# Attention and a feed-forward layer with rebuilt weights on eight cores: weights issued in portions behind each group's maxima, and residuals added by identity matmuls

## The chip, the cores and the metric

One Trainium2 chip, all eight cores, one launch and no exchange between the cores. The metric is the device time of the slowest core in microseconds, lower is better. Engines: PE (TensorE), DVE (VectorE), ACT (ScalarE), POOL (GpSimd), SP (SyncE, here only the issue of DMAs).

## What is computed

x is 4 sequences of 512 tokens by 512. 32 heads of 16 columns share 8 key and value groups (4 heads a group). All is f32, and the weights of queries and keys are large (factor 8), so scores need exact maxima and more than bf16.

```python
# attention, causal, with rotary embedding; x: (4, 512, 512)
q, k, v = x @ Wq.T, x @ Wk.T, x @ Wv.T
attn = softmax(where(causal, rope(q) @ rope(k).T / 4, min))
x = layernorm(x + (attn @ v) @ Wo.T)
# feed-forward, inner size 1792; each weight is rebuilt from two arrays
def W(w, base):
    d = w - base
    return base + mean(abs(d)) * sign(d)
h = silu(x @ W(w1, b1).T) * (x @ W(w3, b3).T)
x = layernorm(x + h @ W(w2, b2).T)
```

The mean of abs(d) is over a whole weight, so no element of a rebuilt weight is known before all of it has been read.

## The kernel before, in words

Two cores share a sequence: each owns 256 of the 512 queries (every second one), computes keys and values of all 512, and rebuilds all of the feed-forward weights for itself. Every instruction is placed by hand on its engine, in a fixed order, with semaphores between engines; nothing is scheduled by a tool.

**Weights.** Three weights make 21 chunks (`3 * NC`, NC = 7) of 128 partitions by 1024 f32: 0 to 6 are the gate's, 7 to 13 the up weights, 14 to 20 the down weights. Each needs two transfers on SP's queue: the base to a place of its own (`load_base`, L224), and w to one of five ring buffers (`load_ring`, L227), which waits for the sign and the absolute sum of the chunk five back. POOL subtracts (`diff`, L267), ACT writes the sign as int8 and for some chunks the sum of absolute values (`sign_abs`, L311), DVE sums the others (`abs_sum`, L457; `ABS_ON_VECTOR`). `CHUNKS_AT` (L54) says at which stage of the attention which chunks' sign and sum stand. When all 14 chunks of the first two weights are summed, `sums`, a matmul with ones (`mean`, L792) and `coefficients` give the mean, and DVE rebuilds chunk by chunk (`make`, L551). ACT writes its high part (`high`, L401), DVE or POOL the low part (`low`): the feed-forward products are three matmuls each (`three`, L858) of high and low parts.

**Attention.** The loop over stages `st` is written out on every engine (L378, L559, L800): eleven stages for eight groups. In stage st, PE does the first scores of group st (`pass1`, six units), DVE takes their maxima with the mask (`maximum`, L504), PE turns the maxima (`turn_max`, L725), DVE splits them into two bf16 rows in the one buffer mT (`copy_max`, L515) and ACT sends these 4 KB as two further rows of the queries (`send_max`, L374, a DMA on ACT's queue). With them the scores of group st - 2 come out of PE with the maximum taken off (`pass2`, L734, which waits for `max_in` of its group), ACT exponentiates (`exp_unit`), PE multiplies by the values (`pv`), and the result of group st - 3 is turned and normalised (`turn_o`, `normalise`). `copy_max` waits for the landing of the send before, since there is one mT. The output projection (`project_out`, L782) has four parts over woT, the first in stage 8, the others behind the last stage.

**SP's order (L217 to L258).** x turned, rotary tables, Wq; base and ring of chunks 0 to 4; bases 5 and 6; six transfers of query parts (`send_parts`); then, as fast as the ring allows, base and ring of the chunks 5 to 13 (bases two ahead), woT, the rows of x that the residual needs (into y), and chunks 14 to 20. Only the ring's waits pace them.

**Between attention and feed-forward.** DVE adds x to the projection in PSUM (`residual`, L590), takes mean and variance (bn_stats, bn_aggr), POOL raises the variance to -0.5 (`power`, behind all its differences and two low parts in its order), DVE normalises (`norm`, L600), PE turns the result, ACT and DVE split it into XH and XL, and the feed-forward starts with the gate of chunk 0. PE runs `keep_clock` (L648), matmuls whose result nobody reads, `WARM_NORM` = 5 of them before the turn and `WARM_SPLIT` = 5 behind it. The same `residual` and `norm` follow the down products, then SP stores y.

## Time and profile before

| what | us |
| --- | --- |
| median of 3 runs (196.77 to 204.16) | 197.08 |
| the profiled execution | 196.99 |
| its span, core 6, the slowest | 195.2 |
| its other cores | 187.2 to 194.3 |
| granted PE clock, core 6, share of 2.4 GHz | 0.911 |
| busy PE / DVE / ACT / POOL, core 6 | 159.0 / 134.2 / 104.3 / 68.2 |

The span is from the first to the last instruction of a core; the time of an execution has 1.8 us around it here. Rows below name a line of the kernel (L860), an engine and out<-in tiles; "PS" is PSUM, "mT" the turned maxima, "mH" the first step of `copy_max`, "ring" and "base" the weights as loaded, "WH" and "WL" their rebuilt high and low parts. ACTq and SPq are the engines' issue of DMAs. A releaser behind "<-" is what ended the idle time before the instruction. An f32 matmul is recorded twice in some rows (two matmuls, "x4").

### The profile page before, as it was taken

Reading aid. Unit: us, or ns where it says so; the run is one execution under the profiler, and the core shown is the slowest. Engines: PE = TensorE matmul, PEld = TensorE weight load, DVE = VectorE, ACT = ScalarE, POOL = GpSimd, SP = SyncE. Lnnn points to the kernel's source line nnn. Section 1 sums busy time; section 2 is a strip of 40 time slices with the busy share of each in tenths; the row PEclk is TensorE's granted clock in tenths of the full one; section 3 lists DMA queues with packets and bytes.
Section 4 is the critical chain, followed back from the end, with each engine's and each line's share of the span. In section 5 each row is a group of like instructions: output and inputs, shape, how many; then the busy total and the mean of one; then the engine's idle time right before and its main releaser. Section 6 shows DMA issues by size and latency. Waiting matters only on the chain.

```text
span 195.2 us, 2975 instructions; the slowest of 8 cores (187.2 to 195.2 us)
## 1 busy us (share of the span) xinstructions
PE 159.0 (81%) x1100; PEld 116.2 (60%) x1100; DVE 134.2 (69%) x280; ACT 104.3 (53%) x144; POOL 68.2 (35%) x40
## 2 busy tenths in 40 slices
PE   7875998996793998949696930599999999999970
PEld 7733876543341454424444420599999999988850
DVE  4072566799593789827515993394999999999053
ACT  0102056789892748906499990215898744454000
POOL 8104025995485841311934799400000000000011
PEclk9997999999997599975999985579999999999995
DMA  5999997986899430899718900000000000000002
GB/s 135 305 359 298 340 342 242 132 279 225 230 311 306 155 108 0 274 296 347 273 46 302 378 31 2 0 3 0 0 3 0 0 3 0 3 0 3 0 0 107
DMA packets 9376, 28.49 MB, mean 146 GB/s; under 512 B 1424, under 2 KB 2448, under 8 KB 9232
## 3 DMA queue, kind: packets, MB, share of 16 engines
q1 hardware_dynamic: 8352, 27.53, 44.4%
q10 hardware_dynamic: 1008, 0.75, 1.4%
q8 instruction: 9, 0.15, 0.3%
q14 instruction: 7, 0.06, 0.2%
HBM read 26.94 MB, written 0.52 MB: 141 GB/s over the span
## 4 chain that ended last, share of the span: by engine, by line
PE 52%; DMA 26%; POOL 6%; issue 4%; DVE 4%; ACT 3%; SPq 2%; POOLq 0%
DMA Qs<-mT 16%; PE PS L860 10%; PE PS L861 10%; PE PS L862 10%; DMA wqT<-wq 7%; PE PS L691 5%; PE PS L669 4%; DMA ring<-ws 3%; POOL ring L270 3%; PE PS L752 3%; PE PS L716 3%; POOL WL L282 2%; PE PS L677 2%; ACT sg L313 1%; DVE masked L511 1%
## 5 line engine op out<-in xcount | busy, mean ns | idle before, releaser
L270 POOL TENSOR_TENSOR ring<-ring,base 128x1024 f32<-128x1024 f32 x21 | 51.5, 2461 | 42.5 <-DMA ring<-ws 34.3
L511 DVE CUSTOM_DVE_ANT_0 masked<-PS,mk 128x256 bf16<-128x256 f32 (+1 forms) x64 | 33.2, 548 | 7.4 <-PE PS L716 7.2
L860 PE MATMUL PS<-XH,WH 128*128 128x256 f32 x112 | 32.3, 289 | 0.0
L861 PE MATMUL PS<-XL,WH 128*128 128x256 f32 x112 | 32.0, 286 | 0.0
L862 PE MATMUL PS<-XH,WL 128*128 128x256 f32 x112 | 31.9, 285 | 0.0
L556 DVE SCALAR_TENSOR_TENSOR base<-sg,coef,base 128x1024 f32<-128x1024 int8 x21 | 30.8, 1473 | 0.0
L366 ACT ACTIVATE Pt<-PS 128x768 f32<-128x768 f32 (+1 forms) x24 | 20.6, 880 | 15.6 <-PE PS L753 15.0
L276 POOL TENSOR_TENSOR rstd<-var,expo 128x1 f32<-128x1 f32 x4 | 2.5, 634 | 66.6 <-DVE var L598 66.6
L752 PE MATMUL PS<-Qs,Ks 98*128 98x512 bf16 (+2 forms) x48 | 17.1, 398 | 10.5 <-DMA Qs<-mT 7.5
L412 ACT ACTIVATE WH<-base 128x1024 fp32r<-128x1024 f32 x21 | 22.0, 1052 | 4.0 <-DVE base L556 3.9
L584 DVE TENSOR_TENSOR WL<-base,WH 128x1024 fp32r<-128x1024 f32 x19 | 22.9, 1209 | 0.0
L861 PEld LDWEIGHTS PS<-XL,WH 128*128 128x128 f32 x112 | 21.9, 196 | 0.0
L860 PEld LDWEIGHTS PS<-XH,WH 128*128 128x128 f32 x112 | 21.9, 196 | 0.0
L862 PEld LDWEIGHTS PS<-XH,WL 128*128 128x128 f32 x112 | 21.8, 195 | 0.0
L313 ACT ACTIVATE sg<-ring 128x1024 int8<-128x1024 f32 x21 | 21.7, 1046 | 0.0
L716 PE MATMUL PS<-Ks,Qs 96*128 96x256 bf16 (+1 forms) x64 | 20.0, 352 | 1.2 <-ACT Qs L332 0.8
L752 PEld LDWEIGHTS PS<-Qs,Ks 98*128 98x128 bf16 x48 | 5.2, 108 | 16.8 <-issue 10.0
L316 ACT ACTIVATE ring<-ring 128x1024 f32<-128x1024 f32 x14 | 14.8, 1058 | 0.4
L763 PE MATMUL PS<-Pt,V 128*32 128x256 f32 (+3 forms) x256 | 13.4, 318 | 0.0
L691 PE MATMUL PS<-parts,pick 128*96 128x512 bf16 x48 | 12.7, 378 | 0.0
L753 PE MATMUL PS<-idb,mk 128*128 128x128 bf16 (+1 forms) x48 | 12.4, 265 | 0.0
L716 PEld LDWEIGHTS PS<-Ks,Qs 96*128 96x128 bf16 x64 | 5.5, 102 | 10.8 <-issue 6.7
(81 smaller groups left out, 253.4 us busy)
## 6 DMA issues: line engine op xcount, KB each, us to landing
base<-bs SPq DMA_DIRECT2D x21, 512.0 KB, 9.4
ring<-ws SPq DMA_DIRECT2D x21, 512.0 KB, 6.3
xT<-xt SPq DMA_DIRECT2D x2, 512.0 KB, 8.7
wqT<-wq SPq DMA_DIRECT2D x2, 512.0 KB, 12.5
woT<-wo SPq DMA_DIRECT2D x1, 1024.0 KB, 8.6
Qs<-parts SPq DMA_DIRECT2D x6, 128.0 KB, 5.2
y<-x SPq DMA_DIRECT2D x1, 512.0 KB, 10.9
out<-y SPq DMA_DIRECT2D x2, 256.0 KB, 2.0
```

The costliest lines, as they stand in the source:

```text
L270: pool.tensor_tensor(ring[c % RING][:], ring[c % RING][:], base(c), ALU.subtract).then_inc(diff_out, 1)
L313: act.activation(signs(c), ring[c % RING][:], ACT.Sign).then_inc(sign_out, 1)
L412: act.activation(WH[wslot(c)][:], base(c), ACT.Copy).then_inc(w_high, 1)
L511: least = dve.tensor_tensor_reduce(masked[:, n % 2, c], PS[:, n % 2, c], mk1[:, S - keys:S], -1.0, -MASKED, ALU.add, ALU.min, negM[:, g % ...
L556: dve.scalar_tensor_tensor(out=base(c), in0=signs(c), scalar=coef[:, c // NC:c // NC + 1], in1=base(c), op0=ALU.mult, op1=ALU.add).then_in ...
L584: dve.tensor_tensor(WL[wslot(c)][:], base(c), WH[wslot(c)][:].bitcast(F32), ALU.subtract).then_inc(w_low, 1)
L691: last = pe.matmul(PS[0:KROWS, PICK_BANKS[n % 3], :], pick[:, side, part, m, :], parts[side][:, part], start=(part == 0), stop=(part == 2))
L716: last = pe.matmul(bank[:, keys * i:keys * (i + 1)], Qs[0:KROWS, GH * g + h0 + i, P * t:P * (t + 1)], Ks[0:KROWS, g, 0:keys], start=True, ...
L752: pe.matmul(to, Ks[0:MROWS, g, P * t:P * (t + 1)], Qs[0:MROWS, h:h + heads, OWN * t:Q], start=True, stop=False)
L860: pe.matmul(to, sH, mH, start=first, stop=False)
L861: pe.matmul(to, sH, mL, start=False, stop=False)
L862: return pe.matmul(to, sL, mH, start=False, stop=last)
```

## The change

SP issues the bases 14 to 16 behind the query parts, and all later weights in eight portions, each behind a wait for the landing of that group's maxima (`LOADS_AFTER_MAX`); woT stands in portion 5, and x for the residual in portion 6. mT becomes two buffers. The stages of sign and sum (`CHUNKS_AT`, `W2_AT`) shift. The first mean and coefficients stand a stage earlier, and DVE makes chunks 0 to 2 ahead of the last `normalise`. The residual x (and later the normalised y) is put into PSUM by an identity matmul (`add_x`) before the projection and before the feed-forward, whose first matmuls then accumulate; statistics and norm read PSUM. The second `keep_clock` goes, and the third coefficient's mean uses another bank, ahead of the up products of chunk 4. "..." marks what is left out (declarations of the semaphore x_added among it).

```diff
@@ -48,12 +48,14 @@
 STAGES = NKV + LAG + 1
+MEAN2_AT = NC - 3
...
 ABS_ON_VECTOR = {1, 3, 5, 7, 9, 11, 13}
-CHUNKS_AT = {0: (0,), 1: (1, 2), 2: (3, 4), 3: (5, 6), 4: (7,), 5: (8, 9), 6: (10,), 7: (11,), 8: (12, 13), 9: (14,), 10: (15, 16)}
-W2_AT = {0: (18,), 1: (19,), 2: (20,)}
-WARM_START, WARM_NORM, WARM_SPLIT = 20, 5, 5
+CHUNKS_AT = {0: (0,), 1: (1, 2), 2: (3, 4), 3: (5, 6), 4: (7, 8), 5: (9, 10), 6: (11, 12), 7: (13, 14), 8: (15,), 9: (16,), 10: (17,)}
+LOADS_AFTER_MAX = ((5, 6), (7, 8), (9, 10), (11, 12), (13, 14), (15, 16), (17, 18), (19, 20))
+W2_AT = {0: (19,), 1: (20,)}
+WARM_START, WARM_NORM = 20, 5
 PICKS = [(0, 0), (0, 1), (1, 0), (1, 1), (1, 2), (1, 3), (0, 2), (1, 4), (1, 5), (0, 3), (1, 6), (1, 7)] + [(0, g) for g in range(4, NKV)]
@@ -119,7 +121,7 @@
     negM = new("negM", [P, 2, 3, GH, QT], F32)
-    mH, mT = (new(n, [2 * GH * QT, P], BF16) for n in ("mH", "mT"))
+    mH, mT = new("mH", [2 * GH * QT, P], BF16), [new(f"mT{i}", [2 * GH * QT, P], BF16) for i in range(2)]
     less = new("less", [2 * GH * QT, 1], F32)
@@ -191,6 +193,10 @@
+    def mean_at(first, count):
+        return PS[:, BANK_M, P:P + count] if first == 0 else PS[:, BANKS_H[MEAN2_AT % 2], 0:count]
@@ -235,23 +241,27 @@
                 load_base(c)
-            send_parts(sp, 0, hi_out)
-            send_parts(sp, 1, mid_out)
-            send_parts(sp, 2, lo_out)
+            for part, made in enumerate((hi_out, mid_out, lo_out)):
+                send_parts(sp, part, made)
+            for c in range(2 * NC, 2 * NC + 3):
+                load_base(c)
             sp.wait_ge(projected, 4)
-            sp.wait_ge(lo_out, 3)
-            for c in range(RING, 2 * NC):
-                if c + 2 in range(NC, 2 * NC):
-                    load_base(c + 2)
-                load_ring(c)
-            sp.dma_start(woT[:], wo).then_inc(wo_in, 16)
-            sp.dma_start(y[:], x).then_inc(x_in, 16)
-            for c in range(2 * NC, 3 * NC):
-                if c == 2 * NC + 3:
-                    sp.wait_ge(pick_copied, len(PICKS))
-                    sp.wait_ge(q_in, 96)
-                load_base(c)
-                load_ring(c)
+            for g in range(NKV):
+                sp.wait_ge(max_in, 16 * (g + 1))
+                for c in LOADS_AFTER_MAX[g]:
+                    load_ring(c)
+                    late = c + 2
+                    if late in range(NC, 2 * NC):
+                        load_base(late)
+                    if late == 2 * NC + 3:
+                        sp.wait_ge(pick_copied, len(PICKS))
+                        sp.wait_ge(q_in, 96)
+                    if late >= 2 * NC + 3 and late < 3 * NC:
+                        load_base(late)
+                if g == 5:
+                    sp.dma_start(woT[:], wo).then_inc(wo_in, 16)
+                if g == 6:
+                    sp.dma_start(y[:], x).then_inc(x_in, 16)
             for t in range(QT):
@@ -373,7 +383,7 @@
                 act.wait_ge(max_copied, g + 1)
-                act.dma_start(Qs[KROWS:MROWS, GH * g:GH * (g + 1), :].rearrange("a h q -> a (h q)"), mT[:]).then_inc(max_in, 16)
+                act.dma_start(Qs[KROWS:MROWS, GH * g:GH * (g + 1), :].rearrange("a h q -> a (h q)"), mT[g % 2][:]).then_inc(max_in, 16)
@@ -413,7 +423,7 @@
             high(1)
-            sign_abs(17)
+            sign_abs(18)
             high(2)
@@ -516,10 +526,10 @@
                 dve.wait_ge(max_turned, g + 1)
-                if g:
-                    dve.wait_ge(max_in, 16 * g)
+                if g >= 2:
+                    dve.wait_ge(max_in, 16 * (g - 1))
                 dve.wait_ge(chain, link(dve.tensor_copy(mH[:], turned)))
-                dve.scalar_tensor_tensor(out=mT[:], in0=mH[:], scalar=less[:], in1=turned, op0=ALU.mult, op1=ALU.add
+                dve.scalar_tensor_tensor(out=mT[g % 2][:], in0=mH[:], scalar=less[:], in1=turned, op0=ALU.mult, op1=ALU.add
                                          ).then_inc(max_copied, 1)
@@ -545,7 +555,7 @@
                 dve.wait_ge(mean_done, 1 if first == 0 else 2)
-                dve.tensor_scalar(coef[:, first:first + count], PS[:, BANK_M, P:P + count], 1.0 / (F * D), None, ALU.mult
+                dve.tensor_scalar(coef[:, first:first + count], mean_at(first, count), 1.0 / (F * D), None, ALU.mult
                                   ).then_inc(coef_out, 1)
@@ -566,12 +576,16 @@
                         copy_max(g1 - 1)
-                    if u == 5 and g3 == NKV - 1:
+                    if u == 3 and g3 == NKV - 2:
                         sums(0, 2)
                         coefficients(0, 2)
-                        make(0)
+                    if u == 0 and g3 == NKV - 1:
+                        make(2)
                     if u == 5 and 0 <= g3 < NKV:
                         normalise(g3)
+                    if u == 5 and g3 == NKV - 2:
+                        make(0)
+                        make(1)
                     if u == 3:
@@ -587,30 +601,27 @@
-            def residual(t, bank, done, count):
+            def statistics(t, bank, done, count):
                 dve.wait_ge(done, count)
-                n = link(dve.tensor_tensor(y[:, t], PS[:, bank, :], y[:, t], ALU.add))
-                dve.wait_ge(chain, n)
-                n = link(dve.bn_stats(bnst[:, t], y[:, t]))
+                n = link(dve.bn_stats(bnst[:, t], PS[:, bank, :]))
                 dve.wait_ge(chain, n)
...
-            def norm(n, done):
+            def norm(n, bank, done):
                 t = n % QT
                 dve.wait_ge(pow_out, n + 1)
-                dve.tensor_scalar(y[:, t], y[:, t], mv[:, t, 0:1], rstd[:, t:t + 1], ALU.subtract, ALU.mult).then_inc(done, 1)
-            make(1)
+                if n < QT:
+                    dve.wait_ge(x_added, t + 1)
+                dve.tensor_scalar(y[:, t], PS[:, bank, :], mv[:, t, 0:1], rstd[:, t:t + 1], ALU.subtract, ALU.mult).then_inc(done, 1)
             copy_on(KT - 1)
-            make(2)
             make(3)
-            dve.wait_ge(x_in, 16)
-            for t in range(QT):
-                residual(t, t, out_done, t + 1)
-            for t in range(QT):
-                norm(t, x1_out)
+            for t in range(QT):
+                statistics(t, t, out_done, t + 1)
+            for t in range(QT):
+                norm(t, t, x1_out)
             for t in range(QT):
@@ -620,12 +631,13 @@
             for i in range(NC):
+                if i == MEAN2_AT:
+                    coefficients(2, 1)
+                    dve.wait_ge(coef_out, 2)
                 gate, up = BANKS_GU[i % 2]
...
                 dve.tensor_tensor(PS[:, BANKS_H[i % 2], :], PS[:, up, :], sg[i % 2][:], ALU.mult).then_inc(hf_out, 1)
-                if i == NC - 3:
-                    coefficients(2, 1)
                 if i == NC - 4:
@@ -639,9 +651,9 @@
             for t in range(QT):
-                residual(t, BANKS_Y[t], y_done, NC + t)
-            for t in range(QT):
-                norm(QT + t, normed)
+                statistics(t, BANKS_Y[t], y_done, NC + t)
+            for t in range(QT):
+                norm(QT + t, BANKS_Y[t], normed)
@@ -783,17 +795,20 @@
                     pe.wait_ge(wo_in, 16)
-                    pe.wait_ge(p1_free, N1 * NKV)
                 for t in range(QT):
-                    last = pe.matmul(PS[:, t, :], OT[:, kk, P * t:P * (t + 1)], woT[:, kk], start=(kk == 0), stop=(kk == KT - 1))
+                    last = pe.matmul(PS[:, t, :], OT[:, kk, P * t:P * (t + 1)], woT[:, kk], start=False, stop=(kk == KT - 1))
                     if kk == KT - 1:
...
+            def add_x(t, bank):
+                pe.matmul(PS[:, bank, :], idf[:], y[:, t], start=True, stop=False).then_inc(x_added, 1)
...
                 pe.wait_ge(filled, 5)
-                pe.matmul(PS[:, BANK_M, P:P + count], ones[:], csum[:, first:first + count], start=True, stop=True).then_inc(mean_done, 1)
+                pe.matmul(mean_at(first, count), ones[:], csum[:, first:first + count], start=True, stop=True).then_inc(mean_done, 1)
@@ -827,7 +842,7 @@
                 score(4)
-                if g3 == NKV - 1:
+                if g3 == NKV - 2:
                     free_turns(turned)
@@ -840,6 +855,10 @@
                 for kk in OUT_AT.get(st, ()):
+                    pe.wait_ge(x_in, 16)
+                    pe.wait_ge(p1_free, N1 * NKV)
+                    for t in range(QT):
+                        add_x(t, t)
                     project_out(kk)
@@ -853,7 +872,8 @@
-            keep_clock(WARM_SPLIT)
+            for t in range(QT):
+                add_x(t, BANKS_Y[t])
@@ -869,15 +889,15 @@
                         pe.wait_ge(hf_out, i - 1)
+                    if i == MEAN2_AT and which == 1:
+                        pe.wait_ge(h_low, MEAN2_AT - 1)
+                        mean(2, 1)
                     for n in range(2):
...
                     last.then_inc(gu_done, 1)
-                    if i == NC - 3 and which == 1:
-                        mean(2, 1)
-            pe.wait_ge(coef_out, 2)
             for j in range(NC):
@@ -887,7 +907,7 @@
                     last = three(PS[:, BANKS_Y[t], :], h_parts[j][:, 0, c], h_parts[j][:, 1, c], WH[slot][:, w], WL[slot][:, w],
-                                 j == 0 and n == 0, j == NC - 1 and n == 1)
+                                 False, j == NC - 1 and n == 1)
                     if n == 1 and (j == NC - 1 or t == QT - 1):
```

## Rows read from the trace of the kernel before

**Rows 1.** The page, its first line.
```profile
span 195.2 us, 2975 instructions; the slowest of 8 cores (187.2 to 195.2 us)
```

**Rows 2.** The page, part 4, the chain that ended last by line.
```profile
DMA Qs<-mT 16%; PE PS L860 10%; PE PS L861 10%; PE PS L862 10%; DMA wqT<-wq 7%; PE PS L691 5%; PE PS L669 4%; DMA ring<-ws 3%; POOL ring L270 3%; PE PS L752 3%; PE PS L716 3%; POOL WL L282 2%; PE PS L677 2%; ACT sg L313 1%; DVE masked L511 1%
```

**Rows 3.** Chain in order of time, core 6: start us, us, what.
```profile
46.05 7.03 DMA Qs<-mT
...
53.97 8.52 DMA Qs<-mT
...
78.03 8.11 DMA Qs<-mT
...
114.55 3.33 POOL ring L270
...
120.66 2.34 POOL WL L282
123.00 0.52 POOL rstd L276
123.54 0.56 DVE y L603
124.14 1.97 PE PS L853 x8
126.11 2.13 PE PS L651 x10
```

**Rows 4.** Waits, core 6: who waited for whom, us, times, longest.
```profile
DVE mH L521 <- DMA Qs<-mT: 9.2, 4, 3.4
```

**Rows 5.** Timeline of DVE, core 6: start us, us, what, idle before.
```profile
70.69 0.28 DVE L521 CAST mH<-PS 16x128 bf16<-16x128 f32 x1
...
77.15 0.28 DVE L521 CAST mH<-PS 16x128 bf16<-16x128 f32 x1
...
94.96 0.28 DVE L521 CAST mH<-PS 16x128 bf16<-16x128 f32 x1 [1.07 <-DMA Qs<-mT]
```

**Rows 6.** DMA issues, core 6: size of each, median us to landing.
```profile
ring<-ws SPq DMA_DIRECT2D x21, 512.0 KB, 6.3
...
Qs<-mT ACTq DMA_DIRECT2D x8, 4.0 KB
```

**Rows 7.** Windows, core 6: us, busy PE PEld DVE ACT POOL, PEclk, DMA share, GB/s.
```profile
35.90:112.50 76.60, 62.84 (x509) 31.13 (x507) 53.29 (x165) 57.15 (x81) 42.34 (x19) 0.91 0.72 231
78.00:98.00 20.00, 15.31 (x132) 7.68 (x134) 12.11 (x40) 11.01 (x15) 8.07 (x4) 0.83 0.86 290
115.50:116.00 0.50, 0.00 (x0) 0.00 (x0) 0.50 (x2) 0.50 (x1) 0.50 (x1) 0.96 0.00 0
129.50:130.00 0.50, 0.50 (x6) 0.50 (x5) 0.50 (x2) 0.00 (x0) 0.00 (x0) 0.89 0.00 0
```

**Rows 8.** The same of core 1.
```profile
76.00:78.00 2.00, 1.93 (x32) 0.92 (x24) 1.59 (x8) 1.64 (x4) 0.24 (x1) 1.00 1.03 417
```

**Rows 9.** Timeline of PE, core 6.
```profile
98.60 1.98 PE L788 MATMUL PS<-woT,OT 128*128 128x512 f32 x4
...
112.49 1.28 PE L651 MATMUL PS<-ones 128*128 128x128 f32 x10
```

**Rows 10.** Timeline of PE, core 0.
```profile
98.08 3.38 PE L788 MATMUL PS<-woT,OT 128*128 128x512 f32 x4
```

**Rows 11.** Timeline of ACT, core 6.
```profile
106.69 1.04 ACT L313 ACTIVATE sg<-ring 128x1024 int8<-128x1024 f32 x1
```

**Rows 12.** Timeline of DVE, core 6, behind its third make.
```profile
109.60 6.07 DVE L556 SCALAR_TENSOR_TENSOR base<-sg,coef,base 128x1024 f32<-128x1024 int8 x2
```

**Rows 13.** Chain in order of time, core 6, the ending.
```profile
187.66 0.70 DVE y L592
...
188.39 0.71 DVE bnst L594
```

**Rows 14.** Timeline of POOL, core 6, the ending.
```profile
191.29 0.78 POOL L276 TENSOR_TENSOR rstd<-var,expo 128x1 f32<-128x1 f32 x1 [1.18 <-DVE var L598]
```

More of the change, by code:

```diff
@@ L91, in layer @@
     sums_out, mean_done, coef_out = sem("sums_out"), sem("mean_done"), sem("coef_out")
-    var_out, pow_out, x1_out = sem("var_out"), sem("pow_out"), sem("x1_out")
+    var_out, pow_out, x1_out, x_added = sem("var_out"), sem("pow_out"), sem("x1_out"), sem("x_added")
     x1_turned, x1_high, x1_low = sem("x1_turned"), sem("x1_high"), sem("x1_low")
```

## The prediction

> **What bounds the kernel now.** I read the clock and span of all cores first, then the page, the chain of waits, the table of waits, the timelines of DVE, PE, ACT and POOL, and the windows with the DMA share. All sums are made on core 6, the slowest; the profiled execution took 196.99 us with a span of 195.2 us [rows 1], so 1.8 us lie around the span, and 196.99 stands 0.09 us under the median of 197.08 us.
>
> The chain has two costs that are not arithmetic. The first is the small transfer of the maxima: 16% of the span is "DMA Qs<-mT" [rows 2]. Four of the eight sends are on the chain; they took 7.03 to 8.52 us [rows 3] for 4 KB [rows 6], and DVE alone waited 9.2 us for them [rows 4]. The reader is to see that one undisturbed stage of attention takes 6.5 us (70.69 to 77.15) while the next two take 8.9 us on the mean (77.15 to 94.96) [rows 5]. The undisturbed stage is one whose send met an idle DMA.
>
> The second is the tail before the first normalisation. POOL does the difference of the last weights until 117.88 (114.55 + 3.33), then two low parts (2.34 us the second), and only then the power at 123.00; DVE's norm starts at 123.54 and PE's transposes at 124.14 [rows 3]. PE itself had finished the attention at 112.49 [rows 9]. So POOL, fed late with weights, holds the end of this part, and PE idles for 10 us behind a last warm-up. From 128.25 on PE is busy without a hole until the end of the feed-forward part: 59.4 us to 187.64, where its first output tile is done; the second takes 1.4 us more, and then comes the ending [rows 13].
>
> **The change part by part.**
>
> *Portions.* One chunk is 512 KB, 0.524 MB [rows 6]. SP now issues bases 14 to 16 before the first portion, and then after each landing of a group's maxima: portions 0 to 2 of four chunks (2.1 MB), 3 of three (1.6), 4 of two (1.05), 5 of four and woT (3.15), 6 of four and y (2.6), 7 of two. Over the attention stages the DMA moved 231 GB/s on the mean and 290 in a loaded stretch [rows 7]; a portion runs without the present holes, and on core 1 417 was reached [rows 8]: I take 330, and 6.4 us for 2.1 MB. I write S for the send of a group's maxima and L for its landing. A send under load lands 7.0 to 8.5 us later or when the portion ahead has drained, whichever is first.
>
> Bases 14 to 16 go out at 36 to 37.3 and are through at about 43; L0 43.5. Portion 0 runs 43.5 to 50; S1 is 46.05 as now, L1 50.5 (now 53.1). Where I say "wanted", it is the time at which PE reaches the score products of that group, a stage of 6.0 to 6.5 us behind the one before it, undisturbed [rows 5]. Those of group 1 want it at 52.1: no stall. Portion 1 from 50.6 drains at 57.3, S2 53.0, L2 57.7, wanted at 58.0. Portion 2 drains at 64.5, L3 65.0, wanted at 64.3: stall 0.7. Portion 3 drains at 70.3, wanted at 71.4. Portion 4 drains at 74.5, wanted at 77.3. Portion 5 is the big one: issued at 75, S6 78.3, L6 78.3 + 7.5 = 85.8, wanted at 83.7: stall 2.1. So the products of group 6 start at 85.8, now 95.0 [rows 5]: 9.2 us gained here. Each hand-over from a drained portion to the next is 0.5 to 1 us of idle DMA; that is in these times. No chunk's sign or absolute sum is late in this order; the ring waits are on chunks five back, which are done a stage before.
>
> *Second buffer of the maxima.* DVE no longer waits for the last send before it overwrites. But PE's score products wait for the same landing, in the same stage, and ACT sends the next maxima only behind those. So alone it is worth under 0.5 us a stalled stage; it is contained in the times above.
>
> *First residual on PE.* Two matmuls of 512 f32 columns are the same shape as the output projection's, 1.98 us a pair at full clock [rows 9] and 3.38 at half [rows 10]. They stand before the first output projection, in the stage of group 6's products, behind a new wait for x. Behind it in PE's queue stands everything of the attention's end. That is what is late next: y is the last transfer of portion 6, issued from 85.8, 2.6 MB, so it lands 8 us later, at 94.0. PE reaches the wait 3.6 us after the group's products, at 89.4, and idles 4.6 us. The granted clock fell 2.2 us after PE became idle at 113.77 [rows 7, 9], so it will be at half (1.2 GHz): residual 3.35 and projection 3.35, and the next stage starts at 100.7. It starts at 100.5 now. The 9.2 us are given back whole: 4.6 by the wait, 1.9 by the added pair, the rest by the clock. Bounds for this step: from -6 us (transfers at 400 GB/s) to +6 (at 231).
>
> *Coefficients and weights made a stage earlier.* DVE makes chunks 0 to 2 before it normalises the last group. At 1.27 us each without POOL and 3.04 with it (two in 6.07 [rows 12]) this is 3.8 to 9 us beside PE's last products; by then the differences are done, so 3.8, and the last transpose is 0.3 us late (bounds 0 and 5). PE's end of attention becomes 112.5 + 0.2 + 0.3 = 113.0. Chunks 19 and 20 land by 98.5 and their differences end by 103.5, before anybody asks for them, so POOL's 9 us of differences at the end are gone.
>
> *What is late next at the norm.* ACT has one chunk (17) instead of two behind the last copy. A chunk's sign and absolute sum take 2.13, so it is done at 106.69 + 0.2 + 2.13 = 109.0 and the first high part (1.05) at 110.1 [rows 11]. POOL's first low part meets DVE's fourth "make" and takes 3.3 (POOL beside such a one of DVE: 3.33 [rows 3]), the second 0.5 + 2.34, the power 0.52: the norm starts at 116.9 instead of 123.54, 6.6 us earlier. DVE's statistics end at 114.1 and are hidden by this; so the residual additions taken out there (2 x 0.70) gain nothing.
>
> *Second residual in place of the warm-up.* PE is idle from 114.3 to 117.5, 3.2 us, so I take half clock: transposes 1.97 and the pair 3.35, feed-forward starts at 122.8 instead of 128.25, 5.45 gained. At half the pair costs 1.2 more than the 2.13 of warm-up it replaces; at full clock it costs 1.98 and the transposes 1.0, 2.3 less. The clock came back about 5.4 us after PE resumed (124.14 to 129.5 [rows 3, 7]), now just as the feed-forward begins, so its first 1.4 us are no longer at half: 0.7 gained. Moving the mean of the third coefficient before the up products of chunk 4 costs nothing: DVE forms the sum right behind the product of chunk 3, while PE is still on the gate of chunk 4; were it late, PE would wait for one DVE instruction, 1.3 us at most.
>
> *Ending.* Now residual 0.70, statistics 0.71, power 0.78 [rows 13, 14] and norm; on DVE 1.73 a tile back to back, so the second tile is held up by the first. Without the addition the second tile's statistics start when PE ends (189.05) and its norm 1.05 us earlier. Reading PSUM instead of SBUF is taken as equal (0.70 against 0.71); bounds 0.7 and 1.1 gained.
>
> **Sum:** -5.45 - 0.7 - 1.05 = -7.2; 196.99 - 7.2 = 189.8 us.
>
> *A rule against it.* The row shows a 4 KB send taking 7.0 to 8.5 us with weights moving [rows 3]. The Trainium skill's page "DMA: Bandwidth & Descriptors" (Queues, rings and completion order) says that each DMA engine goes round the queues packet by packet. By that rule what is queued ahead of a send would matter less than that weights move beside it at all, and portions that are themselves in flight would slow it as much as now; the sum by it is the second rival's.
>
> **The rivals.**
>
> *Faster than the sum.* The transfers run at 400 GB/s, as core 1 had it and more [rows 8]. L6 comes at 83.7, no stall; y lands at 90.5; residual and projection at full clock; the stage starts at 94.3, 6.4 us before the forecast's. ACT and POOL follow: norm at 110.5, no drop of the clock (the bet of this case), transposes 1.0 and pair 1.98, feed-forward from 114.15. 196.99 - 14.1 - 0.7 - 1.05 = 181.1. For it: such rates stand in the windows; against it: all cores ask at the same time, and the slowest counts.
>
> *The slower one: every send falls into its predecessor's portion.* The place is the wait of the score products. S(g+1) comes 1 us after L(g), and the portion is issued at L(g): so each send lands 8.1 us later, as the one of 78.03 did [rows 3], a period of 9.1 us, against 6.5 undisturbed. From L1 52.8 this gives L6 at 98.3, y 8.2 us behind it at 106.5, and the next stage at 113.2 behind residual and projection at half clock, 12.5 later than in the forecast: 202.3. It decides against the change from a latency of 7.1 us in every stage on. For it: four of eight sends took so long with no more than 2 MB ahead. Against: small portions 3 and 4 are drained before the sends.
>
> *Little gained.* The portions run at 231 GB/s, the present mean: L6 at 88.9, y at 100.2, stage 6.2 us later than forecast: 196.0. It is also the case where x's wait is all that matters.
>
> **How the numbers follow.** Forecast 0.56, faster rival 0.24, little gained 0.12, slower 0.08. The range reaches from the faster rival (181.5, leaving its tail out) to 195.5, within the little-gained case. Faster by over 2% (below 193.1; 2% is about what a measurement of this kernel tells from no change) 0.80, within 0.12, slower 0.08.
>
> **What would show it.** In the changed profile: the feed-forward's first matmul near 123 (now 128.25); DVE's norm near 117; POOL's differences done before 105; a wait of PE for y of some 4 us before the first residual, at half clock behind it; "DMA Qs<-mT" down from 16% to about 5% of the chain; 8 sends with only the sixth and seventh over 6 us. The prediction is wrong if the transfer of y is no wait, or if the sends still take 7 us in each stage.

## The result, and the profile after

The changed kernel is slower by 1%: 199.57 us median (196.65 to 205.90) against 196.76 us (194.66 to 205.92) in 22 runs each, ratio 1.011 with the interval [1.007, 1.015]. That is clear of no change, but inside the 2% within which the prediction counts two times as equal. The prediction was 189.8 us, with a range to 195.5. The profiled execution took 199.49 us. Span and mean granted clock of three of its cores:

```profile
core 2: 196.5 us, clock 0.904
...
core 4: 197.7 us, clock 0.874
...
core 6: 191.2 us, clock 0.934
```

Core 4, the slowest, had a lower clock than these; I read cores 2 and 6. The chain that ended last, of core 4, by engine and by line, from the page:

```profile
PE 55%; DMA 22%; ACT 7%; DVE 6%; POOL 3%; issue 3%; SPq 2%; POOLq 0%; ACTq 0%
PE PS L880 11%; PE PS L882 11%; PE PS L881 11%; DMA Qs<-mT 11%; DMA wqT<-wq 6%; PE PS L703 5%; DMA y<-x 5%; PE PS L681 4%; PE PS L805 3%; ACT sg L323 3%; POOL WL L292 3%; DVE masked L521 3%; ACT Pt L376 2%; PE PS L689 2%; PE PS L728 2%
```

"DMA Qs<-mT" fell from 16% [rows 2] to 11%, not to 5%, and "DMA y<-x" is new with 5%. The chain of core 6 in time (start, length, what), against [rows 3]:

```profile
...
51.81 7.25 DMA Qs<-mT
...
59.95 7.73 DMA Qs<-mT
...
81.02 7.87 DMA Qs<-mT
...
90.72 7.93 DMA y<-x
...
114.56 2.36 POOL WL L292
...
117.38 2.82 POOL WL L292
120.20 0.52 POOL rstd L286
120.75 0.82 DVE y L617
```

The sends on the chain took 7.25 to 7.87 us (6.0 to 8.1 us on the eight cores, 28 of the 64 sends), so they are hardly shorter than before. The power starts at 120.20, behind two low parts and no longer behind differences. The norm starts at 120.75 (forecast 116.9, before 123.54). What stands ahead of it, on PE of core 6:

```profile
98.69 3.78 PE L805 MATMUL PS<-y,idf 128*128 128x512 f32 x4 [4.20 <-DMA y<-x]
102.26 2.94 PE L799 MATMUL PS<-woT,OT 128*128 128x512 f32 x4
...
114.03 3.60 PE L799 MATMUL PS<-woT,OT 128*128 128x512 f32 x8
```

PE waited 4.20 us for x, and then the residual pair took 3.78 and the first projection 2.94 us, against 1.98 at full clock [rows 9]; the granted clock was 0.50 from 98 to 104 us. The projection ends at 117.6 (114.03 + 3.60), against 112.49 before. On the eight cores the wait was 4.2 to 9.0 us.

Why x is late is seen on core 2. First ACT's sends, then SP's first issue of three portions and of x:

```profile
55.23 0.62 ACTq L386 DMA_DIRECT2D Qs<-mT  x1
...
64.08 0.65 ACTq L386 DMA_DIRECT2D Qs<-mT  x1
...
84.20 0.62 ACTq L386 DMA_DIRECT2D Qs<-mT  x1
...
91.57 0.63 ACTq L386 DMA_DIRECT2D Qs<-mT  x1
```

```profile
53.77 0.33 SPq L237 DMA_DIRECT2D ring<-ws  x1
...
62.94 0.33 SPq L237 DMA_DIRECT2D ring<-ws  x1
...
90.35 0.33 SPq L237 DMA_DIRECT2D ring<-ws  x1
...
92.48 0.94 SPq L264 DMA_DIRECT2D y<-x  x1
```

The window rows of the same core (start and end, busy time of the engines, granted clock, DMA share, GB/s):

```profile
44.00:46.00 2.00, 1.81 (x12) 0.76 (x10) 2.00 (x9) 1.73 (x3) 0.94 (x1) 1.00 0.10 41
...
54.00:56.00 2.00, 2.00 (x15) 1.00 (x13) 1.86 (x9) 1.24 (x4) 0.78 (x1) 1.00 0.00 0
...
64.00:66.00 2.00, 2.00 (x9) 0.86 (x7) 0.92 (x3) 1.67 (x2) 1.11 (x1) 0.50 0.45 109
66.00:68.00 2.00, 2.00 (x16) 1.04 (x14) 2.00 (x4) 1.32 (x3) 0.60 (x1) 0.81 1.02 403
76.00:78.00 2.00, 1.49 (x11) 0.75 (x12) 1.81 (x10) 1.10 (x3) 1.66 (x2) 1.00 0.09 34
...
82.00:84.00 2.00, 1.86 (x27) 1.16 (x26) 1.83 (x11) 1.97 (x4) 2.00 (x2) 1.00 0.00 0
```

The portion behind the send of 55.23 is issued at 62.94, when the send has landed (55.23 + 7.70 = 62.93). Ahead of portion 0 the DMA moves 41 GB/s in a stretch of 2 us, and between later portions 0, 109, 34 and 0; within one it reaches 403. Core 2 stood still the most. By the DMA packets from 42 to 92 us, gaps of over 0.3 us sum up to 6.1 us a core in the mean of the eight (3.2 to 9.2, core 2 the 9.2); the median of the 31 gaps is 1.5 us, the longest 3.2. Over 42 to 92 us core 3 moved, before and after:

```profile
42.00:92.00 50.00, 41.44 (x342) 19.54 (x345) 37.86 (x128) 35.41 (x49) 24.82 (x12) 0.86 0.73 238
```

```profile
42.00:92.00 50.00, 41.34 (x366) 19.54 (x363) 38.62 (x132) 39.97 (x55) 29.16 (x13) 0.90 0.71 251
```

These are 238 GB/s before and 251 after. The mean of cores 0, 2, 3 and 6 is 240 before and 258 after. The kernel before had more idle DMA, 9.9 us a core in the mean.

**Landmarks.** Single cores vary, so I compare the kernels by landmarks: the median over the eight cores of the profiled execution, in us after the core's first send. "Last send" is the eighth; "wait" is PE's for x; "projected" is the end of the output projection; "difference" the end of POOL's last; "norm" DVE's first; "FF" the start of the feed-forward; "end" the end of the span.

| kernel | last send | wait | projected | difference | norm | FF | end |
| --- | --- | --- | --- | --- | --- | --- | --- |
| before | 52.4 | | 70.8 | 75.0 | 81.2 | 85.5 | 152.8 |
| after | 50.5 | 6.5 | 80.4 | 68.4 | 83.6 | 88.0 | 154.0 |
| x in portion 4 | 51.2 | 0 | 78.9 | 70.2 | 80.1 | 83.8 | 150.8 |
| after, no portions | 52.8 | 0 | 72.2 | 64.1 | 75.3 | 80.1 | 146.0 |
| before, with portions | 51.0 | | 70.7 | 70.5 | 78.2 | 82.7 | 149.5 |
| send ahead on SP | 46.0 | 3.3 | 74.3 | 62.3 | 77.4 | 82.1 | 148.5 |
| the same, x in portion 4 | 46.6 | 0 | 71.1 | 61.0 | 74.2 | 79.0 | 145.0 |
| before, shift only | 52.1 | | 70.4 | 63.4 | 75.3 | 79.8 | 146.4 |
| release at the copy | 50.9 | 2.8 | 76.4 | 64.4 | 79.5 | 84.0 | 149.7 |
| send ahead, x 4, late rebuilds | 45.7 | 0 | 68.6 | 60.6 | 72.8 | 77.4 | 143.2 |
| send ahead, x 4, residual on DVE | 45.6 | | 67.1 | 60.6 | 72.0 | 76.5 | |
| late rebuilds and 20 warm-ups | 45.6 | 0 | 68.8 | 61.2 | 73.1 | 76.8 | 142.3 |

The landmarks are good to some 0.7 us: the three kernels with portions behind landings have their last send at 50.5 to 51.2, the three with SP's order of before at 52.1 to 52.8. In some executions the cores of one die, or of both, run at a lower clock and the time is some 5% longer: the ratios leave these out, the medians of few executions hold them, so the lowest time stands beside each, and the end of "residual on DVE" is left out because all eight cores of that execution were at a mean clock of 0.864 to 0.896. The experiments ran in three groups, each on a chip of its own. The kernel before had a median of 200.8 and a lowest time of 195.5 us beside the first ("x in portion 4" to "send ahead on SP" in the table), 204.3 and 197.1 beside the second ("the same, x in portion 4" to "late rebuilds"), and 196.8 and 194.4 beside the third ("residual on DVE" and 20 warm-ups).

### The profile page after: what moved, and what is told of

The parts are those of the page before. It is cut to its first block, busy times and chain, and to the rows that moved or that the text cites. A ratio compares the mean times of both kernels' runs of the same rounds, so it can differ in the third digit from the quotient of the medians.

```text
span 197.7 us, 2968 instructions; the slowest of 8 cores (190.1 to 197.7 us)
## 1 busy us (share of the span) xinstructions
PE 166.1 (84%) x1098; PEld 120.6 (61%) x1098; DVE 130.5 (66%) x276; ACT 103.8 (52%) x144; POOL 66.1 (33%) x40
## 4 chain that ended last, share of the span: by engine, by line
PE 55%; DMA 22%; ACT 7%; DVE 6%; POOL 3%; issue 3%; SPq 2%; POOLq 0%; ACTq 0%
PE PS L880 11%; PE PS L882 11%; PE PS L881 11%; DMA Qs<-mT 11%; DMA wqT<-wq 6%; PE PS L703 5%; DMA y<-x 5%; PE PS L681 4%; PE PS L805 3%; ACT sg L323 3%; POOL WL L292 3%; DVE masked L521 3%; ACT Pt L376 2%; PE PS L689 2%; PE PS L728 2%
## 5 line engine op out<-in xcount | busy, mean ns | idle before, releaser
L280 POOL TENSOR_TENSOR ring<-ring,base 128x1024 f32<-128x1024 f32 x21 | 49.2, 2355 | 32.1 <-DMA ring<-ws 24.9
L880 PE MATMUL PS<-XH,WH 128*128 128x256 f32 x112 | 34.2, 306 | 0.0
L881 PE MATMUL PS<-XL,WH 128*128 128x256 f32 x112 | 33.8, 301 | 0.0
L882 PE MATMUL PS<-XH,WL 128*128 128x256 f32 x112 | 33.8, 301 | 0.0
L566 DVE SCALAR_TENSOR_TENSOR base<-sg,coef,base 128x1024 f32<-128x1024 int8 x21 | 28.7, 1381 | 0.0
L881 PEld LDWEIGHTS PS<-XL,WH 128*128 128x128 f32 x112 | 24.2, 216 | 0.2 <-issue 0.2
L880 PEld LDWEIGHTS PS<-XH,WH 128*128 128x128 f32 x112 | 24.2, 216 | 0.2 <-issue 0.2
L882 PEld LDWEIGHTS PS<-XH,WL 128*128 128x128 f32 x112 | 24.2, 216 | 0.0
L764 PE MATMUL PS<-Qs,Ks 98*128 98x512 bf16 (+2 forms) x48 | 15.4, 365 | 8.3 <-DMA Qs<-mT 4.9
L881 PE MATMUL PS<-WL,h_parts 128*128 128x512 f32 x28 | 12.1, 433 | 0.0
## 6 DMA issues: line engine op xcount, KB each, us to landing
wqT<-wq SPq DMA_DIRECT2D x2, 512.0 KB, 11.5
```

What stands on the lines that cost most here:

```text
L280: pool.tensor_tensor(ring[c % RING][:], ring[c % RING][:], base(c), ALU.subtract).then_inc(diff_out, 1)
L566: dve.scalar_tensor_tensor(out=base(c), in0=signs(c), scalar=coef[:, c // NC:c // NC + 1], in1=base(c), op0=ALU.mult, op1=ALU.add).then_in ...
L880: pe.matmul(to, sH, mH, start=first, stop=False)
L881: pe.matmul(to, sH, mL, start=False, stop=False)
L882: return pe.matmul(to, sL, mH, start=False, stop=last)
```

## The experiments

**x in portion 4.**

```diff
-                if g == 6:
+                if g == 4:
                     sp.dma_start(y[:], x).then_inc(x_in, 16)
```

> The changed kernel with one line moved: x for the residual is loaded in portion 4 (the smallest) and no longer in portion 6. Theory A (the gain is given back at PE's wait for x, which portions 5 and 6 make late): the wait of 4 to 9 us before the first add_x is gone, the next stage starts some 6 us earlier than in the changed kernel (the projection stays at half clock), DVE's norm follows at 114 to 118, time 191 to 193.5 us, 2 to 3% under before. Theory B (the sends of the maxima set the pace anyway, and the products of the last group would wait as long for theirs as PE now waits for x): the wait only moves to the last group's score products, time 196.5 to 198.5 us, as the changed kernel.

197.21 us median of 10, lowest 194.27, ratio to before 0.997 [0.987, 1.006]. The wait is gone and the residual comes 7 us earlier, as theory A had it, but the norm only 3.5, and the time is not 2 to 3% under before. On core 5, DVE, POOL and PE:

```profile
103.90 8.39 DVE L566 SCALAR_TENSOR_TENSOR base<-sg,coef,base 128x1024 f32<-128x1024 int8 x3
```

```profile
105.15 6.06 POOL L280 TENSOR_TENSOR ring<-ring,base 128x1024 f32<-128x1024 f32 x2 [0.52 <-DMA ring<-ws]
```

```profile
112.88 0.66 PE L791 MATMUL PS<-idf,On 128*128 128x128 f32 x2 [4.88 <-DVE On L543]
```

Three rebuilds take 8.39 us (3.67 where POOL is idle) because they meet POOL's last two differences (6.06 us, 4.7 where DVE is quiet). DVE's normalisation of the last group stands behind them, and PE waits 4.88 us. In the changed kernel the wait for x had kept the two apart: there the three took 3.67 us on core 6, and as much on the others.

**Before, with portions; and after, without.** The first takes the kernel before and gives it the portions, the shifted stages and the two buffers (residuals, means and rebuilds stay). The second takes the changed kernel and gives it SP's order of before:

```diff
-            for g in range(NKV):
-                sp.wait_ge(max_in, 16 * (g + 1))
...
+            for c in range(RING, 2 * NC):
+                if c + 2 in range(NC, 2 * NC):
+                    load_base(c + 2)
+                load_ring(c)
+            sp.dma_start(woT[:], wo).then_inc(wo_in, 16)
+            sp.dma_start(y[:], x).then_inc(x_in, 16)
...
```

> The kernel before with the portions, the shifted stages of sign and sum and the second buffer of the maxima only; residuals stay on DVE and x stays last in portion 6. Theory A: PE has no wait for x in the stage of group 6, the projection follows at once, and the DMA's lateness shows only at the last group's products (landing of the eighth send at 97 to 100); norm at 115 to 118, time 189 to 192.5 us. Theory B (portions are worth nothing by themselves because their holes eat the DMA's time): 195 to 198 us.

> The changed kernel with SP's order of before (no waits for the maxima; x and woT ahead of chunks 14 to 20, all paced by the ring); everything else as changed. Theory A: no wait for x, but the sends take 7 to 8.5 us as before, the last differences end at 116 to 118 again and hold POOL's power, so the norm is at 122 to 124, time 195 to 198 us, equal to before within 1%. Theory B (the added matmuls and the moved makes cost, not the portions): slower than before here too, 198 to 200 us.

With portions: 199.57 median of 4, lowest 193.38, just above theory A's 189 to 192.5. Without: 193.68 median of 6, lowest 191.77. Both theories of the second (195 to 198, and 198 to 200) were wrong: without portions POOL's last difference ends at 64.1, before anyone wants it, so it isn't the portions that took the tail away. The feed-forward starts 7.9 us earlier than in the changed kernel.

**The shift alone.**

```diff
-CHUNKS_AT = {0: (0,), 1: (1, 2), 2: (3, 4), 3: (5, 6), 4: (7,), 5: (8, 9), ...
-W2_AT = {0: (18,), 1: (19,), 2: (20,)}
+CHUNKS_AT = {0: (0,), 1: (1, 2), 2: (3, 4), 3: (5, 6), 4: (7, 8), 5: (9, 10), ...
+W2_AT = {0: (19,), 1: (20,)}
-            sign_abs(17)
+            sign_abs(18)
```

> The kernel before with nothing but the shifted stages of sign and absolute sum. Theory (the tail of POOL went because the ring's buffers come free earlier, not because of the portions): the last difference ends 64 to 66 us after the first send (before 75), the sends take their old 7 to 8.5 us, the attention's last projection ends where it did (71), and the first norm follows DVE's three late rebuilds and its residual additions at 76 to 77.5 instead of 81.2; time 4 us under before, 191.5 to 193.5 us in an undisturbed execution. Rival (the portions took the tail away): the last difference stays at 73 or later and the time at 196 to 198.

196.74 median of 6, lowest 190.24. The landmarks came as the theory had them or up to 0.7 us before its range: difference 63.4, projection 70.4, norm 75.3, feed-forward at 79.8. The sends on the chain are about as slow as before (5.5 to 8.6 us). POOL of core 7, against 114.55 3.33 in [rows 3]:

```profile
99.53 2.35 POOL L270 TENSOR_TENSOR ring<-ring,base 128x1024 f32<-128x1024 f32 x1 [0.30 <-DMA ring<-ws]
103.35 2.37 POOL L270 TENSOR_TENSOR ring<-ring,base 128x1024 f32<-128x1024 f32 x1 [1.47 <-DMA ring<-ws]
109.47 3.15 POOL L282 TENSOR_TENSOR WL<-base,WH 128x1024 fp32r<-128x1024 f32 x1 [3.75 <-ACT WH L412]
113.08 2.82 POOL L282 TENSOR_TENSOR WL<-base,WH 128x1024 fp32r<-128x1024 f32 x1 [0.47 <-POOL WL L282]
115.86 0.55 POOL L276 TENSOR_TENSOR rstd<-var,expo 128x1 f32<-128x1 f32 x1
```

Earlier signs and sums free the ring earlier, so SP issues earlier. The DMA of core 3 over the stretch in which before had 238 GB/s:

```profile
42.00:92.00 50.00, 41.83 (x368) 20.06 (x367) 39.70 (x134) 40.11 (x56) 30.29 (x13) 0.90 0.87 286
```

The mean of cores 0, 2, 3 and 6 is 298 GB/s: the pace of before was set by the ring's waits, and two lists of stage numbers lift it. The changed kernel has the same lists and moves 258, so the portions take most of that back.

**The send ahead of its portion.** SP sends the maxima itself as soon as DVE has copied them, and issues the portion right behind; nothing of SP waits for a landing.

```diff
             for g in range(NKV):
-                sp.wait_ge(max_in, 16 * (g + 1))
+                sp.wait_ge(max_copied, g + 1)
+                sp.dma_start(Qs[...], mT[g % 2][:]).then_inc(max_in[g % 2], 16)
```

> The changed kernel, but SP itself sends each group's maxima, in its own queue directly ahead of the portion, and does not wait for their landing (two semaphores by parity in place of one). Theory A (each portion starts only when the send ahead has landed and costs 2 to 3 us of idle DMA; a send is slow because of the weights in flight at its issue): the holes go, x lands by 90 to 94, the norm comes at 110 to 115, time 186 to 190 us. Theory B (a small send among weights takes 6 to 8 us in either queue, being delayed by what runs beside it and not by what is ahead): score products wait as now, time 194 to 199 us.

193.22 median of 4, lowest 190.76, ratio 0.978 [0.955, 1.001]. The time lies between the two theories. Core 3 moves 305 GB/s (251 in the changed kernel), the gaps of the DMA shrink from 6.1 to 1.4 us a core, and PE of core 3 still waits 3.38 us for x:

```profile
42.00:92.00 50.00, 40.88 (x386) 20.00 (x384) 38.57 (x134) 43.26 (x60) 33.02 (x15) 0.92 0.94 305
```

```profile
93.43 3.78 PE L805 MATMUL PS<-y,idf 128*128 128x512 f32 x4 [3.38 <-DMA y<-x]
```

The last send stands at 46.0 instead of 50.5, so that the stages run undisturbed: 6.6 us each (46.0 / 7). One send a core is left on the chain, 8 instead of 28.

**Release at the copy, send on ACT.** SP waits for the copy as in the last diff, but doesn't send: its line with `dma_start` is left out, and ACT keeps the send.

> The changed kernel with SP waiting for DVE's copy of the maxima instead of their landing; ACT still sends them. The portion and the send are then issued within 1 us of each other on two queues. Theory (the holes cost, the order on the queue is secondary): the holes between portions go, x lands some 4 us earlier than in the changed kernel, and the time is 193 to 194.5, as with the send ahead on SP's queue. Rival (a send must be ahead of the portion on the same queue): the sends take 8 us or more, the stages of products come no earlier than in the changed kernel, and the time is 196.5 to 199.

202.11 median of 6, lowest 193.11. The wait for x falls to 2.8 (from 6.5) and the lowest time is in the theory's range. The gaps of the DMA are 3.4 us a core. The feed-forward starts 4.0 us before the changed kernel's and 1.9 behind the send ahead's: of the 5.9 us between those two, the hand-over is worth some 4 and the send's place in front of its portion some 2. The last send comes no earlier than in the changed kernel (50.9); that part of the rival held.

**Both repairs.** Send ahead, and x in portion 4.

> The two repairs together: SP sends the maxima itself directly ahead of each portion (no portion waits for a landing), and x travels in portion 4. Theory (the loss lies in the holes between portions and in the late x): no wait for x in front of the first identity matmul, residual some 3 us earlier than with the send ahead alone, POOL's last difference 64 us after the first send, the first norm 74 after it (with the send ahead alone 77.4), feed-forward at 79 and a time of 188.5 to 190.5 us. Rival (contention gives it back, as when x alone was moved): the wait is gone, but DVE's three rebuilds then meet POOL's differences and take 8 us, PE's last transpose waits 4 us for them, the norm stays at 77 and the time at 192 to 193.5.

189.52 median of 6, lowest 186.60. Norm (74.2) and feed-forward (79.0) came as the theory had them; the last difference came at 61.0, 3 us before its 64, and nobody waits for it. The rebuilds took 3.7 to 3.9 us on six cores; on the two whose rebuilds began earliest they met POOL and took 9.2 and 9.7 us, as in the rival.

**Late rebuilds.**

```diff
-                    if u == 0 and g3 == NKV - 1:
-                        make(2)
...
                         make(0)
-                        make(1)
...
+            make(1)
             copy_on(KT - 1)
+            make(2)
             make(3)
```

> As the kernel with both repairs (SP sends ahead, x in portion 4), but the rebuilds of chunks 1 and 2 stand at their old place behind the last stage. If DVE's early rebuilds meeting POOL's differences hold the last stage, this one has its attention end 2 to 4 us earlier and gains up to 2 us at the norm against its neighbour. If not, the late rebuilds only push DVE's statistics and ACT's high parts back: norm 1 to 2.5 us later, time 1 to 2.5 us above its neighbour's.

199.76 median of 5, lowest 186.71, equal to its neighbour's 186.60. The projection ends 2.5 us and the norm 1.4 us earlier by the landmarks, as expected from rebuilds that hold DVE ahead of the last transpose. Whether the time falls, these executions can't say.

**Residual on DVE, with the good transfers.** The kernel before with the shift, two buffers, the send ahead and x in portion 4; no identity matmul, everything else at its old place.

> The kernel before with the shifted stages, two buffers, the send ahead of each portion on SP's queue and x in portion 4; the residuals stay on DVE, the warm-up, the means and all rebuilds but the first stay at their old places. Its neighbour with the same transfers and both residuals on PE had its first norm 72.8 us after the first send, feed-forward at 77.4 and the end at 143.2. Theory (the PE residuals and the earlier coefficients are worth nothing of their own, as without portions): norm 72.5 to 74, feed-forward 77 to 78.5, and 1 us more at the ending, where DVE adds again: 187.5 to 189 us undisturbed. Rival (with transfers out of the way the residuals on PE pay what was predicted for them): norm as late, feed-forward 79.5 or later, 190 us or more.

193.00 median of 4, lowest 188.41. Norm 72.0 and feed-forward 76.5, half a us before the theory's ranges, against 72.8 and 77.4 with both residuals on PE. The identity matmuls gain nothing ahead of the feed-forward here either. What they gain at the ending, this run doesn't show.

**A longer warm-up.** The kernel with late rebuilds and one number changed:

```diff
-WARM_START, WARM_NORM = 20, 5
+WARM_START, WARM_NORM = 20, 20
```

> The kernel with SP's sends ahead, x in portion 4 and late rebuilds, with 20 instead of 5 warm-up pairs (5.1 instead of 1.28 us) ahead of the first norm's transposes, so that PE isn't idle for 4 us. Theory (the transposes and the second identity pair run at half clock because PE was idle before them): granted clock 1.0 from the warm-up into the feed-forward, the pair 1.98 instead of 2.9 to 3.4 us, transposes some 0.5 us less, feed-forward 76 instead of 77.4 us after the first send, time 185.3 to 186 against 186.7. Rival (the clock is only put off: it falls later, in the feed-forward): the feed-forward starts earlier but its length grows by as much, 186.5 or more. A second one (the warm-up runs over the norm's end): PE's transposes start later than DVE's norm ends.

186.41 median of 6, 184.73 to 187.30, ratio to before 0.951 [0.944, 0.958]: the best of the kernels; the ratio is of all changes together. PE of core 3 without and with it (L662 warm-up, L871 transposes, L804 the second identity pair), then its windows of 2 us:

```profile
109.12 1.28 PE L662 MATMUL PS<-ones 128*128 128x128 f32 x10
114.42 1.97 PE L871 MATMUL PS<-idf,y 128*128 128x128 f32 x8 [4.03 <-DVE y L614]
116.19 3.62 PE L804 MATMUL PS<-y,idf 128*128 128x512 f32 x4
```

```profile
109.63 4.63 PE L662 MATMUL PS<-ones 128*128 128x128 f32 x40
114.94 1.37 PE L871 MATMUL PS<-idf,y 128*128 128x128 f32 x8 [0.68 <-DVE y L614]
116.15 1.88 PE L804 MATMUL PS<-y,idf 128*128 128x512 f32 x4
```

```profile
114.00:116.00 2.00, 1.57 (x8) 1.58 (x9) 1.09 (x2) 0.42 (x1) 0.04 (x1) 0.50 0.00 0
116.00:118.00 2.00, 2.00 (x5) 0.97 (x4) 1.63 (x3) 1.72 (x3) 0.00 (x0) 0.50 0.00 0
```

```profile
114.00:116.00 2.00, 1.26 (x10) 0.83 (x9) 1.53 (x2) 0.37 (x1) 0.56 (x2) 1.00 0.00 0
116.00:118.00 2.00, 2.00 (x8) 0.94 (x7) 1.71 (x3) 1.78 (x3) 0.00 (x0) 1.00 0.00 0
```

The transposes go from 1.97 to 1.37 and the pair from 3.62 to 1.88 us; the granted clock is 1.00 instead of 0.50 in both windows. Core 3 shows the most: the pair took 2.46 to 3.62 us on the eight cores without, and 1.88 on seven of them with. The feed-forward starts 0.6 us earlier (theory: 1.4) and its remaining part is 0.3 us shorter (142.3 - 76.8 against 143.2 - 77.4), so the clock wasn't only put off, as the first rival had it. The second rival did not hold: the warm-up ends at 114.26 and PE still idles 0.68 us for DVE's norm. How much of the time this is worth stays open: the lowest is 2 us under the neighbour's, but on another chip, and the landmarks say 0.9.

## Why the prediction was wrong

**What failed: the gain of the portions.** The term that failed is "9.2 us gained here", at the start of group 6's products. Core 6 gained 6.0 us there (95.0 to 89.0):

```profile
89.03 0.59 PE L764 MATMUL PS<-Qs,Ks 98*128 98x512 bf16 x1 [2.46 <-DMA Qs<-mT]
```

The median core gained 1.9 (51.4 to 49.5 us after the first send). The other terms of the prediction come within 2 us. Each row is the change from before to after in one stretch, in us (core 6 by its span, the median core by the time after its first send):

| stretch | forecast | core 6 | median |
| --- | --- | --- | --- |
| up to group 6's products | -9.2 | -6.0 | -1.9 |
| from there to the end of the projection | +9.7 | +10.9 | +11.5 |
| from there to the norm | -7.1 | -7.8 | -7.2 |
| from there to the feed-forward | +1.2 | +0.3 | +0.1 |
| from there to the end | -1.75 | -1.5 | -1.3 |
| sum | -7.2 | -4.0 | +1.2 |

Two things are in the 9.2. First, they were read on core 6, the latest of the eight in that execution: its products of group 6 started 55.4 us after its first send, those of the median core 51.4. So some 4 of the 9.2 us were the lag of this core behind the median one. Its own span did fall, from 195.2 to 191.2 us, and so did those of cores 0 and 3; the other five got longer.

Second, the portions were slower than taken. The step said "each hand-over from a drained portion to the next is 0.5 to 1 us of idle DMA"; where a portion ran dry at all, the gap was 1.5 us in the median and up to 3.2, because the next portion is issued only behind the landing of a send. And the step took 330 GB/s. Outside the gaps the cores reached 286 to 304, so that 2.1 MB take some 7.1 us instead of 6.4. The landings of core 6 slipped by it: L2 59.1, L3 67.7 and L6 88.9 against 57.7, 65.0 and 85.8. Taking away the wait for the landing alone gives 4.0 us back at the start of the feed-forward, the send in front of its portion 1.9 more.

**The sends.** "Only the sixth and seventh over 6 us" was wrong. A send took 6.0 to 8.1 us wherever it was on the chain, three to five times on each core. The rule "or when the portion ahead has drained" itself held as far as the packets show it: in 27 of the gaps a send stood beside the portion ahead, and it had landed 0.6 us behind that portion's last packet at the latest; behind the small portion 4 a send took 3.2 to 4.5 us. It was the portions that drained late. The Trainium skill's page "DMA: Bandwidth & Descriptors" (Queues, rings and completion order) says that an engine takes packets from its queues in turn. That weights moving beside a send matter agrees with the 6.0 to 8.1 us; that what is queued ahead would matter less, no run here shows. The price of the slower rival was wrong too: the period of the stages was 7.2 us (50.5 / 7), not 9.1.

**First residual on PE.** Of this step the mechanism was right and the size small (11.5 us instead of 9.7 in the table above): x landed at 98.65 on core 6 (forecast 94.0), of which 3.1 us are L6 and 1.5 a portion that took 9.7 instead of 8.2 us. PE waited 4.2 us here, near the forecast 4.6, but 6.5 in the median; the half clock behind the wait was there. The next stage started at 105.1 instead of 100.7. How much of this is the residual's own, four kernels show by the start of the feed-forward:

| | residual on DVE | residual on PE |
| --- | --- | --- |
| SP's order of before | 79.8 | 80.1 |
| portions behind landings | 82.7 | 88.0 |
| send ahead, x in portion 4 | 76.5 | 77.4 |

(All have the shift, and all but the kernel at 79.8 two buffers. PE's column has the earlier coefficients too, in the last line with late rebuilds.) The portions cost 2.9 us by themselves and 7.9 with the residual on PE: moved to PE, x is wanted some 15 us earlier (before the first projection at 55, not behind the last at 70), and the portions bring it last. Alone, the residual on PE cost 0.3 us and the portions 2.9; together 8.2.

**POOL's differences at the end.** That they vanish was right, the cause was not: I put it down to the portions, and it is the shift of the stages of sign and sum, which I had only checked for being late. With the portions added to it the last difference ends later again, at 70.5 instead of 63.4. The shift alone starts the feed-forward 5.7 us earlier. By accident that is the 5.45 of my sum, which the portions were to bring. So the sum should have read: -5.7 for the shift, +0.3 for the PE residual, the other rebuilds and the buffers, +7.9 for the portions with x in them, which is 85.5 to 88.0, and -1.3 behind it (67.3 to 66.0 from feed-forward to end): +1.2 in the landmarks, against 1.1% or 2.1 us measured. Where the other 0.9 us lie stays open; the landmarks are of one execution of each kernel.

**Coefficients and weights a stage earlier.** In the changed kernel the three rebuilds took 3.67 us beside PE's last products (forecast 3.8). They meet POOL as soon as the stage comes earlier: 8.39 us with x in portion 4, and a wait of 4.88 for PE, near the bound of 5. With the send ahead, putting two of them back brings the projection's end 2.5 us forward.

**What is late next at the norm.** The order of steps was right: ACT's high part, two low parts of POOL, the power (118.5 to 124.7 on core 2). The whole stands 3.9 us later on core 6 because the last stage does, from which the chain goes by ACT to these low parts. The statistics, forecast 2.3 us ahead of the power's start, end only 0.2 ahead of it.

**Second residual in place of the warm-up, and the ending.** The clock was at half for the pair only in part: it took 2.4 to 3.6 us on five cores (forecast 3.35) and 1.88, which is full clock, on three. Feed-forward to end became 1.3 us shorter, against 0.7 + 1.05. The pair of norms from PSUM takes 1.53 us against 1.17 from SBUF, which I had taken as equal.

**The rivals.** The "little gained" case, with portions at 231 GB/s (L6 88.9, y 100.2), came nearest in its times, but by another mechanism: the portions run faster than that, at 286 to 304 GB/s, and the DMA stands still between them. The slower rival named the right place, the send behind its portion, at the wrong price.

## What to carry to other kernels

A transfer that is released by the landing of another pays for that landing each time, and the DMA stands idle for it (6.1 us a core here, 1.4 without). To put a small urgent transfer first, issue it on the same queue directly ahead of the bulk and release both by the producer of its data. Before a prefetch is reordered, look at what paces it: here two lists that say when buffers are consumed were worth more than the whole reordering. Before a gain read on the slowest core goes into a sum, ask whether the other cores have it to gain: 9.2 us on core 6 were 1.9 in the median. And an operand that is moved to an earlier consumer (x from the end of a projection to its start) has to be moved in the transfer's order too; its place in the queue is part of the change. A wait on an idle TensorE costs its half clock as well (3.78 us for a pair instead of 1.98), which cheap matmuls in front of the wait give back.

## What the runs showed of the hardware that was not expected

A 4 KB send on its own queue took 6.0 to 8.1 us from issue to landing on the chain of the changed kernel, beside weights at some 300 GB/s, and 3.2 to 4.5 behind the small portion 4. Ahead of its own portion on SP's queue the seventh send still took 7.0 to 9.4 us on the eight cores of the kernel with late rebuilds, behind woT and the portion before; on core 4 woT (1 MB) was issued 1.5 us ahead of it:

```profile
78.21 0.42 SPq L264 DMA_DIRECT2D woT<-wo  x1
79.67 0.62 SPq L252 DMA_DIRECT2D Qs<-mT  x1
```

```profile
89.20 0.59 PE L763 MATMUL PS<-Qs,Ks 98*128 98x512 bf16 x1 [3.78 <-DMA Qs<-mT]
```

From 79.67 it takes 9.4 us to land, and PE has waited 3.78 us for it when it goes on at 89.20. woT a portion earlier wasn't tried.

DVE's rebuild (int8 and f32 in, f32 out) and POOL's subtraction of the same size slow each other: 1.27 and 2.35 us alone, 3.0 to 3.4 and 3.0 us together.
